# A token's number written to DRAM as 32 bytes in place of 4, in a routed two-expert layer

## The chip, the cores and the metric

The kernel runs on one core of a Trainium2 chip. The metric is the device time of one execution in microseconds; lower is better.

## What is computed

The input is 8 sequences of 1024 tokens with 512 features, 8192 tokens in all. A layer norm, an attention-like block (three 512x512 projections, a running sum along each sequence, a gated second block) and a residual come first, then a second layer norm and a mixture of experts in which each token is multiplied by the matrices of its two best experts out of 8.

```python
def _L0_ffn_ref(hidden_states, weight, bias, router_weight, router_bias):
    flat = hidden_states.reshape(b * s, h)
    logits = flat @ router_weight.T + router_bias
    scores = jax.nn.softmax(logits, axis=-1)
    _, topk_idx = jax.lax.top_k(scores, K)
    y = jnp.einsum('th,ehk->tek', flat, weight) + bias[None]
    sel = jnp.take_along_axis(y, topk_idx[:, :, None], axis=1)
    out = sel.sum(axis=1).reshape(b, s, h)
    return out
x = x + _L0_attn_ref(_layernorm(x, axis=-1), L0_attn_w_qkv, L0_attn_w_swiglu, L0_attn_w_out)
x = x + _L0_ffn_ref(_layernorm(x, axis=-1), L0_ffn_weight, L0_ffn_bias, L0_ffn_router_weight, L0_ffn_router_bias)
```

## The kernel before

Since the two chosen experts' outputs are only added, the kernel adds the two experts' weights instead: 8 experts make 28 pairs (`NP`), and each pair's summed matrix lies in DRAM (`pair_weights`, written by the units `unit_load`, `unit_add`, `unit_hi`, `unit_lo`, `unit_store` during the first part). Every token then belongs to one pair.

**Token tiles.** The first part is a loop of 64 tiles `i` of 128 tokens (about 19.5 us each), written out by hand for each engine and linked by semaphores. Engine queues are in order. Its last piece gives the router's logits of a tile.

**Routing.** After every eighth tile (`BLK`) VectorE's `route(b)` finds each token's pair, and its position in that pair's stretch of a table `token_scratch` in DRAM: 28 stretches of `STRIDE` = 10240 places. GpSimd's `place(t)` then writes the 128 token numbers of tile `t` (the SBUF tile `tok`, column `t`) to the places in `pot`: one indirect DMA of 128 writes, and 64 of them in all. The places that no token takes must hold the number 8192 (one past the last token, which later DMAs skip), so SyncE fills the whole table first, from the tile `zt` (columns of `XGA`), in `load_consts`; `dix0` counts those fills.

**Pair tiles.** The second part is a loop over 91 tiles `J` of 128 tokens that all belong to one pair: 20 (`EARLY`) made of the tokens of the first 48 token tiles, and 71 (`LATE`). VectorE's `table(late)` decides which stretch each tile is. GpSimd's `read_ids(late)` then reads one row of the table (128 places) for each of these tiles, 20 rows early and 71 rows late, into `idi`, one row per SBUF partition. VectorE casts them to floats (`idf`, line 1130), TensorE transposes them (`ids`, line 1464), and VectorE casts them to `idx` (line 1134), by whose columns GpSimd gathers a tile's tokens from DRAM (`gather`, line 468) and later scatters its output (`scatter`, line 473).

**Where the late read stands.** Its row list is made while the pair tiles run. GpSimd issues `read_ids(1)` in its loop at J = 12; VectorE's instruction that waits for it stands in its queue at J = 15, ahead of `xb(15)` and `ya(15)` (`ya` adds the residual and frees a PSUM bank); TensorE's `ids(1)` stands at J = 16 (`IT_J`), ahead of `mm(16)`, the matmuls of that tile. GpSimd's `gather(20)`, the first late tile, follows VectorE's line 1134.

```python
                if J == IT_J:
                    ids(1)
                mm(J)
```

SyncE's queue holds the loads of tokens, the units' loads and stores, and in the second part `load_pair(t)`: up to 2 MB of a pair's weights for tile `t`, skipped by a condition where they are already in SBUF.

Of the kernel before, what the change touches and what calls it, by code (L numbers as in the profile page):

```python
# [5 lines left out]
T = 64  # L6
H = 512
E = 8
NP = E * (E - 1) // 2
# [3 lines left out]
EARLY = 20  # L13
LATE = T + NP - 1 - EARLY
STRIDE = 10240
ROW = 528
LN_EPS = 1e-05
RMS_EPS = 1.1920929e-07
Q1 = 1.0 + RMS_EPS
Q0 = LN_EPS * RMS_EPS  # L20
MAGIC = 12582912.0
# [4 lines left out]
def build_program(nc, x, xt, wq, wk, wv, wu, wg, wo, wm, bm, wr, br, consts, out):  # L26
    f32, f32r = mybir.dt.float32, mybir.dt.float32r
    bf16, u32, i32 = mybir.dt.bfloat16, mybir.dt.uint32, mybir.dt.int32
# [5 lines left out]
    NJ = EARLY + LATE  # L34
    Z = T - 1
    EB = NB - 3
    ET = BLK * (EB + 1)
# [8 lines left out]

    x1d = nc.dram_tensor("x1_scratch", [T * 128, ROW], f32).ap()
    x1v = x1d.rearrange("(t p) h -> t p h", p=128)
    pwd = nc.dram_tensor("pair_weights", [NP + 1, 128, 4096], f32).ap()
    pbd = nc.dram_tensor("pair_biases", [NP + 1, H], f32).ap()  # L50
    ixd = nc.dram_tensor("token_scratch", [NP * STRIDE, 1], i32).ap()
    ixr = ixd.rearrange("(r c) o -> r (c o)", c=128)

    ctx = ExitStack()
    with ctx:
        def sb(name, shape, dt=f32):
            return ctx.enter_context(nc.sbuf_tensor(name, shape, dt))
# [8 lines left out]
        def blk(n, m=1):  # L66
            at = n * 512 + (32 if n >= 18 else 0)
            return B[:, at:at + m * 512]
# [11 lines left out]
        UA = blk(20, 4)  # L80
        UB = [blk(24), blk(25)]
        SU = [blk(26), blk(27)]
        tab = sb("tab", [128, 3 * NJ + 256])
        idx = tab[:, 0:NJ].bitcast(u32)
        tc, tw = [tab[0:1, (1 + n) * NJ:(2 + n) * NJ].bitcast(i32) for n in range(2)]
        idi = tab[0:LATE, 3 * NJ:3 * NJ + 128].bitcast(i32)
        idf = tab[0:LATE, 3 * NJ + 128:3 * NJ + 256]
        XGA = sb("XGA", [128, 2 * ROW])
        zt = XGA[:, 0:448].bitcast(i32)
        XG = [XGA[:, n * ROW:(n + 1) * ROW] for n in range(2)]  # L90
        XG += [B[:, 20 * 512 + 32 + n * ROW:20 * 512 + 32 + (n + 1) * ROW] for n in range(5)]
        XG += [B[:, 12 * 512 + n * ROW:12 * 512 + (n + 1) * ROW] for n in range(3)]
# [7 lines left out]
        def w3(slot, part, k, lo=0, n=512):  # L100
# [10 lines left out]
        LT = sb("LT", [2 * E, 128])  # L111
        revf = sb("revf", [128, E])
        seg = sb("seg", [128, NP * BLK], bf16)
        tok = sb("tok", [128, T], i32)
        trib = sb("trib", [128, 128], bf16)
        oneb = sb("oneb", [128, 128], bf16)
        q80 = sb("q80", [128, NP], bf16)
# [42 lines left out]
        s = {n: sem("s_" + n) for n in (  # L160
# [3 lines left out]
            "Km Vm Qm TW TKV TQ Gm Um HT Om XR LG LTT RM TT IT GT MM").split()}  # L164
# [4 lines left out]
        SETUP = 7  # L169
        dix0 = sem("d_ix0")  # L170
# [6 lines left out]
        dscat = [sem(f"d_scat{n}") for n in range(2)]  # L177
# [40 lines left out]
        def sync_program(e):  # L218
# [17 lines left out]
                    e.dma_start(home[c].rearrange("p (k n) -> p k n", k=4), src).then_inc(dw[c], 16)  # L236

            def load_consts():
                e.wait_ge(s["setup"], SETUP)
                for n in range(5):  # L240
                    e.dma_start(ixd.rearrange("(n p j) o -> n p (j o)", n=5, p=128)[n], zt).then_inc(dix0, 16)
                for o, i_ in ((wrs[:, :, :], wr.rearrange("(k p) e -> p k e", p=128)),
                              (brc[0:E, :], br.rearrange("(e a) -> e a", a=1)),
                              (trib[:, :], consts["tri"]), (oneb[:, :], consts["oneb"]), (revf[:, :], consts["rev"]),
                              (seg[:, :], consts["seg"]), (tok[:, :], consts["tok"]), (q80[:, :], consts["q80"]),
                              (qrow[:, :], consts["qrow"]), (qnum[:, :], consts["qnum"]), (jcol[:, :], consts["jcol"])):
                    e.dma_start(o, i_).then_inc(dconst[1], 16)

            def store(i):
                e.wait_ge(s["x1"], i + 1)  # L250
# [74 lines left out]
            for i in range(T):  # L325
                if i + 3 < T:
                    load_x(i + 3)
                if i + 2 < T:
                    load_xt(i + 2)
                if i == 0:  # L330
                    load_consts()
                if i >= 2:
                    store(i - 2)
                if i == 2:
                    pair_bias_load()
                for u in units(i - 2):
                    unit_store(u)
                if i == 3:
                    pair_bias_store()
                for u in units(i + 1):  # L340
                    unit_load(u)
                if i == Z - 1:
                    e.wait_ge(s["rt"], tab_done[0])
                    for u in range(NU - 4, NU):
                        e.wait_ge(dust[u % 4], nth(u, 4))
                    e.wait_ge(dpbs, 16)
                    e.wait_ge(s["xx"], T)
                    load_run(0)
                    load_run(1)
# [20 lines left out]
        def pool_program(p):  # L370
# [64 lines left out]
            def place(t):  # L435
                if t % BLK == 0:
                    p.wait_ge(s["rt"], placed[t // BLK])
                if t == 0:
                    p.wait_ge(dix0, 80)
                    p.wait_ge(dconst[1], 176)  # L440
                p.indirect_dma_start(ixd, bass.IndirectOffsetOnAxis(ap=pot[:, t:t + 1], axis=0),
                                     tok[:, t:t + 1], None).then_inc(dscat[t // (ET)], 16)

            def read_ids(late):
                lo, nj = (ET, LATE) if late else (0, EARLY)
                hi = T if late else ET
                p.wait_ge(dscat[late], 16 * (hi - lo))
                p.wait_ge(s["rt"], rows_made[late])
                p.indirect_dma_start(idi[0:nj, :], None, ixr,
                                     bass.IndirectOffsetOnAxis(ap=rowi[0:nj, 0:1], axis=0)).then_inc(did[late], 16)  # L450

            def gather(J):
# [262 lines left out]
        def vector_program(v):  # L715
# [247 lines left out]
            def table(late):  # L963

                f, end, beg, c, ge, gb, hold = [rtmp[:, k * 32:k * 32 + NP] for k in range(7)]
# [6 lines left out]
                j0, nj = (EARLY, LATE) if late else (0, EARLY)  # L972
# [12 lines left out]
                if late:  # L985

                    ready()
                    v.scalar_tensor_tensor(out=f, in0=f, scalar=MAGIC, in1=tkn[:, :],
                                           op0=ALU.add, op1=ALU.subtract).then_inc(s["rt"], 1)
                    yield  # L990
                    ready()
                    v.tensor_scalar(f, f, 1.0, None, ALU.max).then_inc(s["rt"], 1)
                    yield
                    ready()
                    v.tensor_reduce(col, f, AX.X, ALU.add).then_inc(s["rt"], 1)
                    yield
                    ready()
                    v.scalar_tensor_tensor(out=f, in0=runq[:, :], scalar=col, in1=f,
                                           op0=ALU.is_gt, op1=ALU.add).then_inc(s["rt"], 1)
                    yield  # L1000

                    ready()
                    v.wait_ge(s["bef"], 1)
                    v.tensor_tensor(before, before, other(f), ALU.mult).then_inc(s["rt"], 1)
                    yield
                    ready()
                    v.tensor_reduce(end, before, AX.X, ALU.add).then_inc(s["rt"], 1)
                    yield
                else:
                    ready()  # L1010
                    v.tensor_scalar(f, f, MAGIC, MAGIC, ALU.add, ALU.subtract).then_inc(s["rt"], 1)
                    yield

                    v.wait_ge(dix0, 80)
                    ready()
                    v.scalar_tensor_tensor(out=c, in0=f, scalar=32.0, in1=qnum[:, :],
                                           op0=ALU.mult, op1=ALU.subtract).then_inc(s["rt"], 1)
                    yield
                    ready()
                    v.tensor_tensor(before, other(c), of(c), ALU.is_ge).then_inc(s["rt"], 1)  # L1020
                    yield
                    ready()
                    v.tensor_reduce(place_, before, AX.X, ALU.add).then_inc(s["rt"], 1)
                    yield
                    ready()
                    v.tensor_tensor(before, before, other(f), ALU.mult).then_inc(s["rt"], 1)
                    yield
                    ready()
                    v.tensor_reduce(end, before, AX.X, ALU.add).then_inc(s["rt"], 1)
                    yield  # L1030
# [96 lines left out]
                yield "table"  # L1127
                ready()
                v.wait_ge(did[late], 16)
                v.tensor_copy(idf[0:nj, :], idi[0:nj, :]).then_inc(s["rt"], 1)  # L1130
                yield "ids"
                ready()
                v.wait_ge(s["IT"], 1 + late)
# [514 lines left out]
```

## Time and profile before

| what | value |
|---|---|
| median of 3 runs | 1641.19 us (1640.24 to 1642.75) |
| the profiled execution's own time | 1646.27 us |
| its span on the core | 1644.4 us |
| TensorE (PE) busy | 1580.5 us, 96% of the span |
| VectorE, GpSimd, ScalarE busy | 1213.7, 996.4, 569.9 us |
| TensorE's mean granted clock | 0.99 |

The profile is one execution. Its own time is 5.1 us above the median, so a difference worked out in it is added to the median. PE is TensorE's matmuls, DVE is VectorE, ACT is ScalarE, POOL is GpSimd and SP is SyncE. L449 is line 449 of the kernel. An issue of a DMA on POOL is counted as busy while POOL makes its descriptors; the DMA lands later.

### The profile page before, as it was taken

The numbers are of one execution on the slowest core, as the hardware profiler recorded it, in microseconds if no ns is written. First come the engines' busy times: TensorE is split into PE (matmuls) and PEld (weight loads), VectorE is DVE, ScalarE is ACT, GpSimd is POOL, SyncE is SP. The second block draws the span as 40 slices with busy tenths as digits, with TensorE's granted clock in tenths as the row PEclk, the third lists the DMA queues.
The fourth block names the chain that finished last, engine by engine and source line by source line (L and its number), as shares of the span: only waits on it lengthen the run. The fifth ranks groups of instructions, "written<-read, shape, count | busy, mean of one in ns | idle before, by whom it ended". The sixth has DMA issues, their size and how long they took to land.

```text
span 1644.4 us, 27374 instructions
## 1 busy us (share of the span) xinstructions
PE 1580.5 (96%) x7987; PEld 1287.6 (78%) x7987; DVE 1213.7 (74%) x2436; ACT 569.9 (35%) x1088; POOL 996.4 (61%) x1253
## 2 busy tenths in 40 slices
PE   8899999999999999999999999999999867999998
PEld 5788888888888888888888888878888656777776
DVE  7777778877877787778778877897886654556555
ACT  4333333333333333333333333333333313333332
POOL 2546665676677667665766686557654365556563
PEclk9999999999999999999999999999999988999999
DMA  7122333333333343333433343333435496599885
GB/s 233 48 92 91 128 136 124 125 131 136 117 116 117 116 160 129 126 128 119 142 116 116 116 147 135 125 113 135 144 117 184 135 306 212 170 379 346 295 296 186
DMA packets 135387, 258.57 MB, mean 157 GB/s; under 512 B 18519, under 2 KB 19297, under 8 KB 135242
## 3 DMA queue, kind: packets, MB, share of 16 engines
q1 hardware_dynamic: 118442, 222.62, 39.2%
q0 software_dynamic: 16800, 34.21, 6.2%
q8 instruction: 68, 1.11, 0.3%
q14 instruction: 77, 0.63, 0.1%
HBM read 321.00 MB, written 101.11 MB: 257 GB/s over the span
## 4 chain that ended last, share of the span: by engine, by line
PE 84%; DVE 3%; issue 3%; another core or an unknown queue 2%; DMA 2%; SPq 2%; ACT 1%; DVEq 0%; POOL 0%; POOLq 0%; ACTq 0%
PE pU L1348 4%; PE pG L1348 3%; PE pK L1348 3%; PE pV L1348 3%; PE pG L1350 3%; PE pK L1350 3%; PE pO L1350 3%; PE pO L1348 3%; PE pO L1349 3%; PE pK L1349 3%; PE pG L1349 3%; PE pV L1349 3%; PE pV L1350 3%; PE pQ L1349 3%; PE pQ L1348 3%; PE pQ L1350 3%
## 5 line engine op out<-in xcount | busy, mean ns | idle before, releaser
L784 DVE RECIPROCAL B<-B 128x512 f32<-128x512 f32 x64 | 214.6, 3353 | 2.2
L388 POOL TENSOR_SCALAR sa<-ss,hinv,ep 128x1 f32<-128x1 f32 x128 | 44.1, 345 | 240.1 <-ACT B L576 239.6
L402 POOL TENSOR_TENSOR F<-B,F 128x512 fp32r<-128x512 f32 x64 | 82.5, 1289 | 140.2 <-ACT F L598 140.2
L473 POOL DMA_INDIRECT out_dram<-B,tab x91 | 95.9, 1054 | 116.2 <-DVE B L866 85.6
L812 DVE SCALAR_TENSOR_TENSOR B<-B,nm,pO 128x512 f32<-128x512 f32 x64 | 47.8, 747 | 148.3 <-PE pO L1350 148.3
L433 POOL TENSOR_TENSOR R<-B,R 128x512 fp32r<-128x512 f32 x112 | 142.3, 1290 | 0.0
L428 POOL TENSOR_TENSOR B<-B 128x512 f32<-128x512 f32 x112 | 141.5, 1287 | 0.0
L1348 PE MATMUL pK<-R,F 128*128 128x512 f32 x256 | 107.0, 418 | 2.0 <-DVE F L744 2.0
L1348 PE MATMUL pG<-R,F 128*128 128x512 f32 x256 | 106.4, 416 | 1.5 <-POOL F L402 1.4
L1348 PE MATMUL pU<-R,F 128*128 128x512 f32 x256 | 106.4, 416 | 0.0
L1348 PE MATMUL pV<-R,F 128*128 128x512 f32 x256 | 101.5, 396 | 1.5 <-DVE B L758 1.5
L1348 PE MATMUL pO<-R,F 128*128 128x512 f32 x256 | 99.9, 390 | 2.2 <-DVE F L804 2.2
L1350 PE MATMUL pK<-R,F 128*128 128x512 f32 x256 | 101.0, 394 | 0.0
L1348 PE MATMUL pQ<-R,F 128*128 128x512 f32 x256 | 100.0, 391 | 0.9 <-DVE R L738 0.9
L1350 PE MATMUL pG<-R,F 128*128 128x512 f32 x256 | 100.9, 394 | 0.0
L1349 PE MATMUL pK<-R,F 128*128 128x512 f32 x256 | 100.6, 393 | 0.0
L1350 PE MATMUL pU<-R,F 128*128 128x512 f32 x256 | 100.3, 392 | 0.0
L1349 PE MATMUL pU<-R,F 128*128 128x512 f32 x256 | 100.2, 391 | 0.0
L1349 PE MATMUL pG<-R,F 128*128 128x512 f32 x256 | 99.9, 390 | 0.0
L1350 PE MATMUL pO<-R,F 128*128 128x512 f32 x256 | 99.8, 390 | 0.0
L1349 PE MATMUL pV<-R,F 128*128 128x512 f32 x256 | 99.8, 390 | 0.0
L1350 PE MATMUL pV<-R,F 128*128 128x512 f32 x256 | 99.7, 390 | 0.0
(256 smaller groups left out, 4540.7 us busy)
## 6 DMA issues: line engine op xcount, KB each, us to landing
R<-pair_weights SPq DMA_DIRECT2D x93, 2048.0 KB, 12.1
pair_weights<-R SPq DMA_DIRECT2D x112, 512.0 KB, 3.9
B<-in_wm SPq DMA_DIRECT2D x112, 256.0 KB
B<-pair_biases SPq DMA_DIRECT2D x93, 256.0 KB, 13.8
x_scratch<-B SPq DMA_DIRECT2D x64, 264.0 KB
B<-in_x SPq DMA_DIRECT2D x64, 256.0 KB
B<-in_xt SPq DMA_DIRECT2D x32, 256.0 KB
XTB<-in_xt SPq DMA_DIRECT2D x32, 256.0 KB
```

The lines of the kernel that those rows point to most:

```text
L388: p.tensor_scalar(sa[:, r, j:j + 1], ss[:, r, j:j + 1], hinv[:, 0:1], ep[:, r:r + 1], ALU.mult, ALU.add).then_inc(s[f"ra{j}"], 1)
L402: p.tensor_tensor(fr(3)[0], DD, fr(2)[1], ALU.subtract).then_inc(s["yl"], 1)
L428: p.tensor_tensor(SU[u % 2], UA[:, k * 512:(k + 1) * 512], UB[u % 2], ALU.add).then_inc(s["ua"], 1)
L433: p.tensor_tensor(lo, SU[u % 2], hi.bitcast(f32), ALU.subtract).then_inc(s["ul"], 1)
L473: p.indirect_dma_start(od, bass.IndirectOffsetOnAxis(ap=idx[:, J:J + 1], axis=0), YO[J % 4], None, bounds_check=T * 128 - 1, oob_is_err=Fa ...
L784: v.reciprocal(DD, DD).then_inc(s["rec"], 1)
L812: v.scalar_tensor_tensor(out=X1[i % 2], in0=XX[i % 4], scalar=nm[:, r:r + 1], in1=pO[:, :], op0=ALU.subtract, op1=ALU.add).then_inc(s["x1" ...
L1348: pe.matmul(bank[:, :], th, w3(slot, 0, k), start=(k == 0), stop=False)
L1349: pe.matmul(bank[:, :], th, w3(slot, 1, k), start=False, stop=False)
L1350: ins = pe.matmul(bank[:, :], tl, w3(slot, 0, k), start=False, stop=(k == 3))
```

## The change

Each place of the table becomes 8 words wide (`WIDE`). A token's number is written with the 7 words that stand behind it in `tok`, so each of the 128 writes of a `place` carries 32 bytes; only word 0 of a place is used. The table grows from 1.15 MB to 9.2 MB, so it takes 40 fills of the same size in place of 5; they leave `load_consts` and are issued four at a time in token tiles 1 to 10. `read_ids` reads rows of 4096 bytes in place of 512, the early ones into `XGA` and the late ones into two blocks of `B`, and VectorE's cast picks every eighth word.

```diff
+WIDE = 8
+FILLS = 5 * WIDE
-    ixd = nc.dram_tensor("token_scratch", [NP * STRIDE, 1], i32).ap()
+    ixd = nc.dram_tensor("token_scratch", [NP * STRIDE, WIDE], i32).ap()
...
-        idi = tab[0:LATE, 3 * NJ:3 * NJ + 128].bitcast(i32)
-        idf = tab[0:LATE, 3 * NJ + 128:3 * NJ + 256]
+        idf = tab[0:LATE, 3 * NJ:3 * NJ + 128]
...
+        idi = [XGA[0:EARLY, 0:128 * WIDE].bitcast(i32), blk(18, 2)[0:LATE, :].bitcast(i32)]
...
-        tok = sb("tok", [128, T], i32)
+        tok = sb("tok", [128, T + WIDE - 1], i32)
...
             def load_consts():
-                e.wait_ge(s["setup"], SETUP)
-                for n in range(5):
-                    e.dma_start(ixd.rearrange("(n p j) o -> n p (j o)", n=5, p=128)[n], zt).then_inc(dix0, 16)
...
+            def fill(n):
+                if n == 0:
+                    e.wait_ge(s["setup"], SETUP)
+                e.dma_start(ixd.rearrange("(n p j) o -> n p (j o)", n=FILLS, p=128)[n], zt).then_inc(dix0, 16)
...
                 if i == 0:
                     load_consts()
+                for n in range(4 * i - 4, 4 * i):
+                    if 0 <= n < FILLS:
+                        fill(n)
                 if i >= 2:
                     store(i - 2)
...
                 p.indirect_dma_start(ixd, bass.IndirectOffsetOnAxis(ap=pot[:, t:t + 1], axis=0),
-                                     tok[:, t:t + 1], None).then_inc(dscat[t // (ET)], 16)
+                                     tok[:, t:t + WIDE], None).then_inc(dscat[t // (ET)], 16)
...
-                p.indirect_dma_start(idi[0:nj, :], None, ixr,
+                p.indirect_dma_start(idi[late], None, ixr,
...
-                v.tensor_copy(idf[0:nj, :], idi[0:nj, :]).then_inc(s["rt"], 1)
+                v.tensor_copy(idf[0:nj, :], idi[late].rearrange("p (c o) -> p c o", o=WIDE)[:, :, 0]).then_inc(s["rt"], 1)
```

SyncE's queue around tile 0 and tile 1, before. `wrs` to `jcol` are the constants of the routing, `in_x` and `in_xt` the tokens' loads:

```order
L227 DMA B<-in_xt 128x512
L241 DMA token_scratch<-XGA 128x448 x5
L247 DMA wrs<-in_wr 128x4x8
L247 DMA brc<-in_br 8x1
L247 DMA trib<-c_tri 128x128
...
L222 DMA B<-in_x 128x512
L227 DMA XTB<-in_xt 128x512
L222 DMA B<-in_x 128x512
L227 DMA B<-in_xt 128x512
L252 DMA x_scratch<-B 128x528
```

The same place in the changed kernel:

```order
L229 DMA B<-in_xt 128x512
L246 DMA wrs<-in_wr 128x4x8
L246 DMA brc<-in_br 8x1
L246 DMA trib<-c_tri 128x128
...
L224 DMA B<-in_x 128x512
L229 DMA XTB<-in_xt 128x512
L251 DMA token_scratch<-XGA 128x448 x4
L224 DMA B<-in_x 128x512
L229 DMA B<-in_xt 128x512
L251 DMA token_scratch<-XGA 128x448 x4
L256 DMA x_scratch<-B 128x528
```

The five fills ahead of the constants are gone, and four stand behind the two token loads of each of the tiles 1 to 10, ahead of that tile's store.

GpSimd's queue around the late read, before; `out_dram` is a `scatter` and `x_scratch` a `gather`:

```order
L441 DMA token_scratch<-tok,pot 286720x1 x4
L468 DMA B<-x_scratch,tab 128x528
L473 DMA out_dram<-B,tab 8192x512 x2
L449 DMA tab<-token_scratch,rowi 71x128
L473 DMA out_dram<-B,tab 8192x512 x4
L468 DMA XGA<-x_scratch,tab 128x528 x2
```

And in the changed kernel:

```order
L448 DMA token_scratch<-tok,pot 286720x8 x4
L475 DMA B<-x_scratch,tab 128x528
L480 DMA out_dram<-B,tab 8192x512 x2
L456 DMA B<-token_scratch,rowi 71x1024
L480 DMA out_dram<-B,tab 8192x512 x4
L475 DMA XGA<-x_scratch,tab 128x528 x2
```

No instruction moved here; the writes are 8 words wide, and the read takes 71 rows of 1024 words in place of 128.

## Rows read from the trace of the kernel before

**Rows 1.** The page: busy time, and the span in 40 slices

```profile
PE 1580.5 (96%) x7987; PEld 1287.6 (78%) x7987; DVE 1213.7 (74%) x2436; ACT 569.9 (35%) x1088; POOL 996.4 (61%) x1253
PE   8899999999999999999999999999999867999998
```

**Rows 2.** Busy time by engine in two stretches (us, count), granted clock, DMA share

```profile
60.00:240.00 180.00, 180.00 (x926) 149.35 (x925) 131.98 (x264) 62.62 (x126) 99.67 (x142) 1.00 0.29 100
1420.00:1640.00 220.00, 209.34 (x1007) 165.98 (x1005) 129.64 (x189) 79.92 (x123) 125.02 (x119) 1.00 0.84 302
```

**Rows 3.** PE's waits, 1300 to 1420 (total, times, longest); timeline behind two gaps

```profile
PE pG L1332 <- ACT B L641: 8.9, 2, 6.1
PE pG L1332 <- DVE F L840: 6.4, 1, 6.4
...
1383.56 1.12 PE L1332 MATMUL pG<-ident,B 128*128 128x128 f32 x4 [2.76 <-ACT B L641]
...
1398.38 0.66 PE L1332 MATMUL pU<-ident,B 128*128 128x128 f32 x4 [3.49 <-ACT B L641]
```

**Rows 4.** The two reads of the table by line, and time from issue to landing

```profile
L449 POOL DMA_INDIRECT tab<-token_scratch,rowi x2: 1058/1452/1847, 1153.0 to 1361.3; - x2
DMA to landing us min/median/max: 5.5/6.9/8.3
L1130 DVE CAST tab<-tab x2: 206/215/224, 1159.6 to 1369.7; 20x128 f32<-20x128 int32 x1, 71x128 f32<-71x128 int32 x1
```

**Rows 5.** Timeline of the late routing's steps: start, us, what, idle before

```profile
1345.98 0.16 DVE L1111 TENSOR_TENSOR rowi<-rtmp,jcol 128x1 uint32<-128x1 f32 x1
...
1346.39 0.22 PE L1456 MATMUL pX<-ident,rtmp 71*1 71x71 f32 x1 [2.33 <-DVE rowi L1111]
...
1361.26 1.85 POOL L449 DMA_INDIRECT tab<-token_scratch,rowi  x1 [0.30 <-DMA token_scratch<-tok,pot]
1369.67 0.22 DVE L1130 CAST tab<-tab 71x128 f32<-71x128 int32 x1
1371.35 0.23 PE L1464 MATMUL pX<-ident,tab 71*128 71x71 f32 x1
1373.95 1.05 POOL L468 DMA_INDIRECT XGA<-x_scratch,tab  x1 [0.34 <-issue]
```

**Rows 6.** DMA packets, first of 1366.3 to 1368.3, then of 1157.0 to 1157.8

```profile
DMA packets 420, 0.61 MB, mean 307 GB/s; under 512 B 148, under 2 KB 148, under 8 KB 420
q0 software_dynamic: 174, 0.11, 25.0%
...
DMA packets 156, 0.25 MB, mean 312 GB/s; under 512 B 29, under 2 KB 39, under 8 KB 156
q0 software_dynamic: 26, 0.01, 4.7%
```

**Rows 7.** DMA, 1365.8 to 1366.3, then 1366.3 to 1373.5

```profile
DMA packets 97, 0.20 MB, mean 397 GB/s; under 512 B 0, under 2 KB 0, under 8 KB 97
...
DMA packets 1299, 2.60 MB, mean 361 GB/s; under 512 B 224, under 2 KB 224, under 8 KB 1299
q1 hardware_dynamic: 914, 1.81, 70.3%
```

**Rows 8.** The stretch behind one of PE's gaps, columns as in Rows 2

```profile
1359.80:1362.80 3.00, 2.94 (x9) 2.43 (x10) 2.29 (x5) 1.30 (x3) 2.54 (x2) 0.52 0.78 157
```

**Rows 9.** Fills and writes of the table by line (ns min/median/max)

```profile
L241 SPq DMA_DIRECT2D token_scratch<-XGA x5: 447/473/822, 27.9 to 30.3; - x5
L441 POOL DMA_INDIRECT token_scratch<-tok,pot x64: 954/969/1672, 325.9 to 1352.6; - x64
```

**Rows 10.** What SP waited for, 20 to 220; a token load and its first reader

```profile
SPq L251 <- POOL B L412: 111.3, 8, 16.5
73.44 0.37 SPq L222 DMA_DIRECT2D B<-in_x  x1
96.93 0.68 DVE L722 BATCH_NORM_STATS2 bst<-B 128x6 f32<-128x512 f32 x1
```

More of the change, by code:

```diff
@@ L82, in build_program @@
         SU = [blk(26), blk(27)]
-        tab = sb("tab", [128, 3 * NJ + 256])
+        tab = sb("tab", [128, 3 * NJ + 128])
         idx = tab[:, 0:NJ].bitcast(u32)
         tc, tw = [tab[0:1, (1 + n) * NJ:(2 + n) * NJ].bitcast(i32) for n in range(2)]
-        idi = tab[0:LATE, 3 * NJ:3 * NJ + 128].bitcast(i32)
-        idf = tab[0:LATE, 3 * NJ + 128:3 * NJ + 256]
+        idf = tab[0:LATE, 3 * NJ:3 * NJ + 128]
         XGA = sb("XGA", [128, 2 * ROW])
         zt = XGA[:, 0:448].bitcast(i32)
+        idi = [XGA[0:EARLY, 0:128 * WIDE].bitcast(i32), blk(18, 2)[0:LATE, :].bitcast(i32)]
         XG = [XGA[:, n * ROW:(n + 1) * ROW] for n in range(2)]
@@ L438, in place @@
                 if t == 0:
-                    p.wait_ge(dix0, 80)
+                    p.wait_ge(dix0, 16 * FILLS)
                     p.wait_ge(dconst[1], 176)
                 p.indirect_dma_start(ixd, bass.IndirectOffsetOnAxis(ap=pot[:, t:t + 1], axis=0),
-                                     tok[:, t:t + 1], None).then_inc(dscat[t // (ET)], 16)
+                                     tok[:, t:t + WIDE], None).then_inc(dscat[t // (ET)], 16)
             def read_ids(late):
@@ L1012, in table @@
                     yield
-                    v.wait_ge(dix0, 80)
+                    v.wait_ge(dix0, 16 * FILLS)
                     ready()
@@ L1628 @@
         "seg": give("c_seg", seg.reshape(128, NP * BLK).astype(bf)),
-        "tok": give("c_tok", (ar[:, None] + 128 * np.arange(T)[None, :]).astype(np.int32)),
+        "tok": give("c_tok", (ar[:, None] + 128 * np.arange(T + WIDE - 1)[None, :]).astype(np.int32)),
         "q80": give("c_q80", np.tile(STRIDE // 128 * q, (128, 1)).astype(bf)),
```

## The prediction

> **What bounds the kernel now.** I read the page first. TensorE is busy 96% of the span, and in the 40 slices it falls below nine tenths only at the two ends and in slices 32 to 34 [rows 1]. So whatever is added must show there or make a new hole. I then asked for two long stretches: from 60 to 240 us TensorE is busy for all 180 us at full clock, with the DMA engines at 29%; from 1420 to 1640 it is busy for 209 of 220 us, with the DMA engines at 84% [rows 2]. Work that TensorE misses in the second part is thus not caught up later; a hole there moves the end. Third, TensorE's waits around the thin slices: between 1300 and 1420 its two costliest groups are 8.9 us on ScalarE and 6.4 on VectorE [rows 3]. That is the stretch of the late routing, where the table is written and read back.
>
> The chain I follow is this: the read of 71 rows, VectorE's cast, TensorE's transposes, VectorE's second cast, the first late gather. The read is issued at 1361.26; two reads took 5.5 and 8.3 us to land [rows 4]. The 8.3 must be the late one: the early one, issued at 1153.0, had its cast at 1159.6, before 8.3 us were over. So the late read lands at 1369.56, and the cast that waits for it starts at 1369.67 [rows 5]. There is no slack on VectorE: it came to this instruction about when the data did. TensorE came to its transpose at 1371.35, and the cast had ended at 1369.89; TensorE's slack is 1.5 us at most, and 1.2 if I keep 0.25 us for the step from one engine to the other (VectorE's row list ended at 1346.14, and TensorE, which waited for it, started at 1346.39 [rows 5]).
>
> **The change, part by part.**
>
> *Fills.* Five become 40, each a median 0.47 us on SyncE [rows 9]. Per tile 1 to 10 that is four issues, 1.9 us of SyncE, and 4 x 229 KB = 0.92 MB, which at the 397 GB/s of a full stretch [rows 7] is 2.3 us of all DMA engines. What is queued behind them on SyncE is the tile's store and the units' loads and stores. SyncE spent 111 us of 20 to 220 us waiting for GpSimd ahead of the stores [rows 10], so 19 us more of issues lie in that. A token load of 73.44 is first read at 96.93, 23 us later [rows 10], against 2.3 us of fills ahead of a load at worst. I cost it at nothing; TensorE's full tiles and the 29% DMA share [rows 2] are the cover. Without it, it would be ten times 2.3, 23 us. The five fills gone from tile 0 free 2.9 us of SyncE ahead of constants that are first used tiles later: nothing.
>
> *Writes.* The 64 indirect writes keep their 128 descriptors. GpSimd's 0.97 us each [rows 9] is descriptor work, so it stays. Data grow from 0.5 to 4 KB per DMA: nothing. The last was issued at 1352.6, and POOL's read comes 8.7 us later, behind a gather and two scatters, with 0.30 us before it put down to the landing [rows 5, 9], as much as POOL shows before its DMAs anyway. A bound below: had the writes to be waited for, faster writes could give at most that 0.3.
>
> *The early read.* 20 rows of 4 KB. In the program TensorE takes it up only at its own fixed place in a later part of that stretch, which has no gap in rows 1; seven more KB on a busy engine are 0.3 us by the rate below. Nothing.
>
> *The late read.* This is the term. 71 rows grow from 512 to 4096 bytes, 36.4 to 290.8 KB. On all 16 engines that is 0.7 us at 397 GB/s, inside the 1.2 us of slack. On one engine it is another matter, so I asked how the read was spread. In the stretch in which it runs, there are 148 packets under 512 B, all of 174 but 26 of the software queue's; at the early read of 20 rows that queue has 26 packets, and ten packets of all queues are between 512 B and 2 KB [rows 6], which is two rows of 512 B on each of ten engines. If the 71 rows were shared out in the same way, there would be some 16 packets of data and 16 of completion. Instead some 130 more small ones came: I read them as something tiny that the other engines do for each row, while the data go through one. Landing speaks for it too. Late minus early is 2.8 us; 0.79 of it is POOL making descriptors (1.85 against 1.06 us [rows 4]); the rest, 2.0 us, is for 26 KB more in total, or 35 KB more on the busiest engine if 20 rows use ten engines and 71 use one. One engine moves 397 / 16 = 24.8 GB/s [rows 7], so 35 KB is 1.4 us, and 0.6 is left for sharing that engine with the weight loads.
>
> The Trainium skill ("DMA: Bandwidth & Descriptors", section "Why a DMA increments its semaphore by 16 and not by 1") says that a DMA is split over the largest number of engines up to 16 that divides its slowest dimension; 71 is prime, so that is one engine, and 20 gives ten. By that rule, the trace agrees. The same section names an exception in which GpSimd's direct copies spread unequal shares; by that the sum would be near nothing.
>
> So, on one engine: 290.8 KB at 24.8 GB/s is 11.7 us, where 36.4 KB was 1.5: 10.2 more. The hardware queue shares the engine: between 1366.3 and 1373.5 it takes 70.3% of 7.2 us, 5.1 us of every engine [rows 7], then it is idle (weights for later tiles wait for tiles not yet multiplied). The old read paid 0.6 of this; the new one, which outlasts it, pays all: 4.5 more. Together the landing moves by 14.7 us, to 1384.3. The bounds: 9 us if the queues share better than I think, 21 if the read gets only half an engine throughout (290.8 KB at 12.4 is 23.5, less 2.1).
>
> Then what waits. VectorE stands at the cast with `xb(15)` and `ya(15)` behind it. TensorE finishes `mm(15)` and stands at `ids(1)` from 1371.35 on. Cast: 0.1 us after landing, 0.22 us long [rows 5] (every eighth word; no row has that, the same cast of packed words is the nearest, and I add nothing, with 0.3 as an upper bound), 0.25 to TensorE: 1384.9. **TensorE idles 13.5 us.** Behind a gap the clock falls: after the gap that ended at 1359.86, three microseconds ran at 0.52 of full clock, about the lower of the two levels (1.2 of 2.4 GHz) [rows 8]. That costs half of 3, **1.4 us**. The first late gather is issued 2.6 us behind the transposes [rows 5], and TensorE has tiles 16 to 19 to multiply before it wants that one; both move together, so no further wait.
>
> Given back: two gaps stand 10 to 25 us behind the new one, of 2.76 and 3.49 us [rows 3]. After 13 us of standstill the weight loads and scatters are all done, so part may vanish. Nothing names their cause, so I take **2 us** of 0 to 9 (both, and the slow clock behind them).
>
> Sum: 13.5 + 1.4 - 2 = **+12.9 us**. The profiled execution has 1646.27; it would show 1659. Against the median 1641.19 it is **1654**.
>
> **The rivals.**
>
> *The read spreads over 15 or 16 engines.* Speaks for it: 71 rows are five for each of 15 engines, 20 KB and 0.8 us at 24.8 GB/s. Against it: the small packets of rows 6. Landing moves by under 1.2 us, TensorE's slack takes it. 1641, chance 0.09. The exception in the Trainium skill's "DMA: Bandwidth & Descriptors" would be this case.
>
> *The read is worse than a full engine*, half of one throughout, because scatters and their own stores share the ring. TensorE idles 20 us: 1662 and more, chance 0.10.
>
> *Faster: the 4-byte writes were in the way.* The eight late `place` DMAs are issued from 1341 to 1353, and TensorE's 6.4 us gap ends at 1359.86. If sub-word writes hold the software queue and 32 bytes do not, this gap and its slow clock go: -7.8. Against it, GpSimd and the DMA engines show nothing slow on those writes. It decides only if the read's cost stays under 7.8, so with the read spread: 1634 to 1638. Chance 0.05. The Trainium skill ("DMA: Bandwidth & Descriptors", section "Specifications") puts the bound below which a write becomes read-modify-write at 512 B; by that 32 bytes would change nothing. No row here tests it.
>
> *The fills are not hidden*, and cost 0.3 to 0.8 us in each of ten tiles while the read is spread: 1645 to 1649. Chance 0.03.
>
> **How the numbers follow.** Forecast (one engine, +8 to +19 alone, 1649 to 1660) 0.73; the others as above. About 0.2%, 3.3 us, is what a measurement of this kernel can tell from no change. Slower: 0.73 + 0.10 + 0.03, so 0.86. Same: 0.09. Faster: 0.05. The range of 1645 to 1662 holds the forecast and the fills' case, and the lower edge of the half-engine one, and leaves out the rest, some 0.2.
>
> **What would show it.** The late read's DMA takes about 23 us from issue to landing; VectorE's cast starts near 1384; TensorE has one new gap of 12 to 15 us ahead of the transpose of the late rows, with some 3 us at half clock behind it; tiles from 60 to 240 us stay full with the DMA share up by about 0.1; the writes stay at 0.97 us. If the read lands in under 11 us, the prediction is wrong at its root; if it lands as said and TensorE's gap is short, I have the order of waits wrong; if the total differs with both right, the given-back term is.

## The result, and the profile after

| | before | after |
|---|---|---|
| median of 11 runs, us | 1642.75 | 1654.28 |
| the profiled execution, us | 1646.27 | 1654.93 |
| its span, us | 1644.4 | 1653.1 |

The ratio is 1.0071, with a 95% interval of 1.0053 to 1.0090: 11.7 us slower (8.7 to 14.8). One of the 11 runs of before took 3923 us; nothing on record says why, and it is left out of the ratio. The profiled execution of before is in the upper part of its runs, so the two spans alone differ by less, 8.7 us.

I read the page of the changed kernel against [rows 1]. Its PE slices:

```profile
PE 1578.0 (95%) x7987; PEld 1290.0 (78%) x7987; DVE 1214.4 (73%) x2436; ACT 570.4 (35%) x1088; POOL 994.1 (60%) x1253
PE   8899999999999999999999999999999765999998
```

The engines' work is the same to 0.3%. The hole of slices 32 to 34 was 8, 6, 7 tenths and is 7, 6, 5. One wait is new, 13.8 us of TensorE on VectorE's cast. The two next to it among the waits of PE from 1300 to 1440 us (total, times, longest; all lines of the kernel are seven further down than before, so L1471 is the transpose that was L1464):

```profile
PE pG L1339 <- ACT B L648: 11.0, 3, 8.3
PE pG L1339 <- DVE F L847: 6.4, 1, 6.4
```

The second is the 6.4 us of [rows 3], unchanged. The first was 8.9 us in [rows 3]; its longest wait ends at 1325.7 us, before the late read is issued, and is 8.3 us here and 6.1 before. In the ten profiles of this case that gap is between 3.1 and 10.2 us, so its growth is not put down to the change. Next POOL's late read by its line (ns, first and last start), which answers to [rows 4]:

```profile
L456 POOL DMA_INDIRECT B<-token_scratch,rowi x1: 1847/1847/1847, 1361.0 to 1361.0; - x1
```

And the timeline of VectorE and TensorE behind it (start, us, what, idle before), which answers to [rows 5] and the last two lines of [rows 3]:

```profile
1384.96 0.27 DVE L1137 CAST tab<-B 71x128 f32<-71x128 int32 x1 [15.35 <-DMA B<-token_scratch,rowi]
...
1385.29 0.38 PE L1471 MATMUL pX<-ident,tab 71*128 71x71 f32 x1 [13.82 <-DVE tab L1137]
...
1402.72 0.66 PE L1339 MATMUL pU<-ident,B 128*128 128x128 f32 x4 [2.10 <-issue]
1416.11 0.66 PE L1339 MATMUL pG<-ident,B 128*128 128x128 f32 x4 [1.51 <-ACT B L648]
```

The read is issued 0.3 us earlier than before and takes POOL the same 1.85 us. The cast, which starts as soon as the data are there, comes 24.0 us after the issue instead of 8.4. VectorE stands for 15.35 us on the DMA, TensorE for 13.82 us on VectorE. Who carries the read shows in the DMA engines. This is the stretch from 1376.5 to 1384.5, the last 8 us of the read:

```profile
DMA packets 69, 0.21 MB, mean 26 GB/s; under 512 B 1, under 2 KB 1, under 8 KB 69
q0 software_dynamic: 35, 0.14, 4.3%
q1 hardware_dynamic: 34, 0.07, 2.2%
```

26 GB/s is one engine of 16 ([rows 7] gave 24.8 for one), 4.3 + 2.2 = 6.5% is about one sixteenth, and the two queues take turns on it, with 35 and 34 packets. The other fifteen engines are idle, and everybody waits for this one. The small packets of [rows 6] are there as well. This is the whole read, from 1361 to 1385 us:

```profile
DMA packets 3664, 5.69 MB, mean 237 GB/s; under 512 B 1205, under 2 KB 1205, under 8 KB 3664
```

One small packet per row on each of fifteen engines would be 71 x 15 = 1065; the rest belongs to other transfers.

The rest, in windows (columns as in [rows 2]), first the tiles with the fills, then what stands behind the new gap:

```profile
60.00:240.00 180.00, 180.00 (x926) 149.37 (x925) 132.00 (x266) 62.66 (x126) 99.68 (x142) 1.00 0.41 141
1385.20:1390.20 5.00, 4.42 (x11) 3.41 (x12) 2.75 (x6) 0.00 (x0) 2.28 (x2) 0.51 0.15 60
```

The fills raise the DMA share from 0.29 to 0.41 and TensorE is still busy for all 180 us. Behind the gap the granted clock is 0.51 over five microseconds, where it was 0.52 over three in [rows 8]: the same low level, for longer.

### The profile page after: what moved, and what is told of

Same layout as the page of the kernel before. It is cut to its first block, busy times and chain, and to the rows that moved or that the text cites. A ratio compares the mean times of both kernels' runs of the same rounds, so it can differ in the third digit from the quotient of the medians.

```text
span 1653.1 us, 27409 instructions
## 1 busy us (share of the span) xinstructions
PE 1578.0 (95%) x7987; PEld 1290.0 (78%) x7987; DVE 1214.4 (73%) x2436; ACT 570.4 (35%) x1088; POOL 994.1 (60%) x1253
## 4 chain that ended last, share of the span: by engine, by line
PE 86%; DVE 4%; DMA 2%; issue 2%; another core or an unknown queue 2%; SPq 1%; ACT 0%; DVEq 0%; POOL 0%; POOLq 0%; ACTq 0%
PE pU L1355 4%; PE pK L1355 3%; PE pG L1355 3%; PE pV L1355 3%; PE pG L1357 3%; PE pK L1357 3%; PE pO L1357 3%; PE pO L1355 3%; PE pO L1356 3%; PE pK L1356 3%; PE pG L1356 3%; PE pV L1356 3%; PE pV L1357 3%; PE pQ L1357 3%; PE pQ L1356 3%; PE pQ L1355 3%
## 6 DMA issues: line engine op xcount, KB each, us to landing
R<-pair_weights SPq DMA_DIRECT2D x93, 2048.0 KB, 11.7
```

## The experiments

My theory was that the 71 rows go through one DMA engine, and that the whole loss comes from this. The rivals were that it is the bytes, however they are spread; that the wider writes or the fills carry part of it; and that something fixed comes with wide rows. Each kernel was compared with the kernel before, on the same chip, and its ratio is to that.

**1. Nine more rows in the late read.** Nobody uses the rows 71 to 79; they only make the number 80.

```diff
-        idi = [XGA[0:EARLY, 0:128 * WIDE].bitcast(i32), blk(18, 2)[0:LATE, :].bitcast(i32)]
+        idi = [XGA[0:EARLY, 0:128 * WIDE].bitcast(i32), blk(18, 2)[0:80, :].bitcast(i32)]
...
-                                     bass.IndirectOffsetOnAxis(ap=rowi[0:nj, 0:1], axis=0)).then_inc(did[late], 16)
+                                     bass.IndirectOffsetOnAxis(ap=rowi[0:80 if late else nj, 0:1], axis=0)).then_inc(did[late], 16)
...
-                v.tensor_copy(idf[0:nj, :], idi[late].rearrange("p (c o) -> p c o", o=WIDE)[:, :, 0]).then_inc(s["rt"], 1)
+                v.tensor_copy(idf[0:nj, :], idi[late][0:nj, :].rearrange("p (c o) -> p c o", o=WIDE)[:, :, 0]).then_inc(s["rt"], 1)
```

> The changed kernel with 80 rows in place of 71 in the late read (the nine more are rows that nobody uses). Theory (71 rows go through one DMA engine, 80 are shared over 16): five rows of 4 KB per engine, 20 KB, under 1 us; the read lands 5.5 to 7 us after issue in place of 23, VectorE's and TensorE's waits of 15 and 14 us go, the time is 1639 to 1645, no change against before. Rival 1 (it is the bytes, however they are spread): 80 rows are no cheaper than 71, 1654 or a little more. Rival 2 (wider writes or the fills carry the cost): the read lands sooner but the time stays above 1650.

Measured: ratio 0.9995 (0.9982 to 1.0009). The lines of its read and of its cast, and the packets from 1361 to 1371 us:

```profile
L456 POOL DMA_INDIRECT B<-token_scratch,rowi x1: 951/951/951, 1361.1 to 1361.1; - x1
...
L1137 DVE CAST tab<-B x1: 298/298/298, 1370.8 to 1370.8; 71x128 f32<-71x128 int32 x1
...
DMA packets 1497, 3.43 MB, mean 343 GB/s; under 512 B 85, under 2 KB 85, under 8 KB 1497
```

The cast, 9.7 us behind the late read's issue, starts without a wait. This trace does not say when within the 9.7 us the read landed; experiment 7 has the same read, and there it took 8.0 us, more than the 5.5 to 7 expected. No engine waits for the read any more, the small packets are gone (85 where there were 1205), and the whole loss is gone, though the read moves 13% more bytes. Both rivals fall: the bytes as such are not the loss, and the wide writes and the 40 fills, which this kernel keeps, cost nothing that these runs can tell. POOL also needs half the time for 80 rows that it needs for 71.

**2. The same in the kernel before.** Places of 4 bytes, and 80 rows in place of 71.

```diff
-        idi = tab[0:LATE, 3 * NJ:3 * NJ + 128].bitcast(i32)
+        idi = tab[0:80, 3 * NJ:3 * NJ + 128].bitcast(i32)
...
-                p.indirect_dma_start(idi[0:nj, :], None, ixr,
-                                     bass.IndirectOffsetOnAxis(ap=rowi[0:nj, 0:1], axis=0)).then_inc(did[late], 16)
+                p.indirect_dma_start(idi[0:80 if late else nj, :], None, ixr,
+                                     bass.IndirectOffsetOnAxis(ap=rowi[0:80 if late else nj, 0:1], axis=0)).then_inc(did[late], 16)
```

> The kernel before (4-byte places) with 80 rows in the late read. Theory: the read lands at 5.5 to 6.5 us after issue in place of 8.3, but TensorE gets to its transpose at the same time as before, so the time is that of before within 0.2% (1640 to 1645). Rival (the old read was already a wait on the path to the end): 2 us faster or more.

Measured: ratio 0.9989 (0.9975 to 1.0003). The two reads now land in 5.2 and 5.6 us, and POOL's part of the late one is 0.95 us. But POOL stands for 3.81 us before it issues the read, and this wait is put down to the landing of the writes:

```profile
DMA to landing us min/median/max: 5.2/5.4/5.6
...
1360.84 0.95 POOL L449 DMA_INDIRECT tab<-token_scratch,rowi  x1 [3.81 <-DMA token_scratch<-tok,pot]
```

Since the interval reached 0.25% below no change, the same kernel was run once more:

> The kernel before with 80 rows in the late read, once more, since its first interval reached from 0.25% faster to no change. Theory (TensorE's own order sets when it reaches the transpose): 0.998 to 1.001 of before. Rival (a shorter read helps a little): 0.9975 or lower, and the interval leaves out 1.

Measured: 0.9990 (0.9974 to 1.0007). Twice 0.1% faster and twice not clear of no change. It is 2 us by the medians and 4 at most, and whether anything is gained over the kernel before stays open. In this second profile the cast starts 7.75 us after the issue and has waited 0.4 us for the read, so 80 rows do not always land in 5.2 us; POOL waits 0.95 us for the writes. The read of before was just short enough for TensorE not to wait for it.

The wait for the writes is one that the prediction put at 0.3 us at most. The profiles of all three kernels with 4-byte places put it down to the writes' landing (0.30, 3.81 and 0.95 us), and none of the seven with wider places does. That would fit writes that land later when their places are 4 bytes apart, but no experiment was made on it. It costs no time that these runs can tell: TensorE reached its transpose without a wait in all three, and the kernel with 80 rows and wide places (0.9995) is no faster than this one.

**3. 72 rows.** As experiment 1 with 72 in place of 80.

> The changed kernel with 72 rows in the late read. Theory with the rule of divisors (the largest number up to 16 that divides the rows): 12 engines of 6 rows, 24 KB each, 1 us; as with 80 rows, 1639 to 1645. Rival (only multiples of 16 are shared, the rest go through one engine): as with 71 rows, 1654 to 1656 and a gap of 14 us.

Measured: ratio 1.0012 (0.9997 to 1.0027).

```profile
L456 POOL DMA_INDIRECT B<-token_scratch,rowi x1: 977/977/977, 1358.9 to 1358.9; - x1
```

The cast starts at 1367.4, 8.5 us behind the issue, without a wait. One row more than 71 does it. Not only multiples of 16 are shared out. By the rule of divisors in the Trainium skill ("DMA: Bandwidth & Descriptors", section "Why a DMA increments its semaphore by 16 and not by 1") 72 rows would use 12 engines; the runs agree, but do not count the engines.

**4. 79 rows.** As experiment 1 with 79, the other prime in reach. One run, with a profile.

> The changed kernel with 79 rows in the late read (eight more rows that nobody uses; 79 is prime, as 71 is). Theory (one engine again, which the read shares with the weight loads): 33 KB more on that engine, 1.3 us at a full engine and 1.8 at the 18 GB/s that the read had in the changed kernel's last 8 us; VectorE's wait for the landing goes from 15.3 to 16.5 to 17.5 us. Rival (what the runs with 72 and 80 rows shortened was something else about having more rows than tiles): the wait shrinks, as there.

Measured: 1655.84 us, one run. VectorE waits 16.4 us where the changed kernel's waited 15.35, and TensorE 14.87:

```profile
1385.09 0.38 PE L1471 MATMUL pX<-ident,tab 71*128 71x71 f32 x1 [14.87 <-DVE tab L1137]
```

The wait grew by 1.05 us, but it also depends on when VectorE gets there. From the read's issue (1358.98) to the cast (1384.77) it is 25.8 us, where the changed kernel had 24.0: 1.8 us more for 33 KB, which is the 18 GB/s of the changed kernel's last 8 us. With 72 and 80 rows the wait is gone and with 79 it is longer, so it is not the size of the row count. Divisors explain all four counts. So would multiples of eight; against that speak the ten packets of two rows each that the early read of 20 rows had in [rows 6].

**5. Half the width.** `WIDE = 4`: rows of 2048 bytes, 20 fills, still 71 rows.

```diff
-WIDE = 8
+WIDE = 4
...
-        idi = [XGA[0:EARLY, 0:128 * WIDE].bitcast(i32), blk(18, 2)[0:LATE, :].bitcast(i32)]
+        idi = [XGA[0:EARLY, 0:128 * WIDE].bitcast(i32), blk(18, 2)[0:LATE, 0:128 * WIDE].bitcast(i32)]
```

> The changed kernel with places of 16 bytes in place of 32 (rows of 2048 bytes, 20 fills in tiles 1 to 5), still 71 rows. Theory: 145 KB on one engine is 5.9 us in place of 11.7, and 4.5 us for sharing stay; landing some 8 us later than before, TensorE's new gap 6 to 8 us in place of 13.8, and less is given back behind it than in the wide case if the two gaps of 2.8 and 3.5 us need the long standstill to vanish; time 1646 to 1651. Rival (a fixed cost that comes with rows wider than 512 bytes, or with the strided cast): the gap stays at 13 to 14 us, 1654.

Measured: 1643.13 us, under the 1646 to 1651 expected; ratio 1.0020 (1.0004 to 1.0037), and a gap of 2.3 us only:

```profile
DMA to landing us min/median/max: 6.3/9.5/12.8
...
1371.28 0.34 PE L1471 MATMUL pX<-ident,tab 71*128 71x71 f32 x1 [2.30 <-DVE tab L1137]
```

The late read is the 12.8. The rival (a fixed cost) falls, but I missed the size. Landing came 12.8 us after issue, 4.5 later than in the kernel before. The 109 KB more at 24.8 GB/s are 4.4, so nothing more was paid for sharing than in the kernel before, where I had put 4.5 us more. TensorE also came to its transpose later after the read's issue than before, so it had more slack. In this execution the hardware queue was done early. From 1363 to 1370.5 us, the last part of the read, it had 29.5% of the engines, 2.2 us of each:

```profile
q1 hardware_dynamic: 428, 0.81, 29.5%
```

The same line of the changed kernel, from 1366 to 1376 us, where it is 7.2 us of each:

```profile
q1 hardware_dynamic: 1317, 2.58, 72.3%
```

By these two traces, what sharing costs depends on how many weight loads are out when the read starts, and that is not the read's own property.

**6. Narrow writes into wide places.** The changed kernel with only the write undone: 4 bytes at every eighth word.

```diff
+    ixw = ixd.rearrange("r (o u) -> (r o) u", u=1)
...
-                p.indirect_dma_start(ixd, bass.IndirectOffsetOnAxis(ap=pot[:, t:t + 1], axis=0),
-                                     tok[:, t:t + WIDE], None).then_inc(dscat[t // (ET)], 16)
+                p.indirect_dma_start(ixw, bass.IndirectOffsetOnAxis(ap=pot[:, t:t + 1], axis=0),
+                                     tok[:, t:t + 1], None).then_inc(dscat[t // (ET)], 16)
...
-                v.tensor_copy(pot[:, b * n:(b + 1) * n], row).then_inc(s["rt"], 1)
+                v.tensor_scalar(pot[:, b * n:(b + 1) * n], row, float(WIDE), None, ALU.mult).then_inc(s["rt"], 1)
```

> The changed kernel, with its wide places, its 40 fills and its read of 71 rows, but the number is written as 4 bytes again, at every eighth word (VectorE multiplies the place by 8). Theory (the width of the writes does nothing): as the changed kernel, 10 to 13 us above before, VectorE's wait 14 to 17 us. Rival (4-byte writes hold the queue): 3 us or more above the changed kernel, and GpSimd's issues of the writes, or the reads behind them, take longer.

Measured: ratio 1.0088 (1.0057 to 1.0118), as the changed kernel's 1.0071. POOL's issues of the writes:

```profile
L449 POOL DMA_INDIRECT token_scratch<-tok,pot x64: 957/972/1449, 326.0 to 1352.2; - x64
```

They take 0.97 us, as in [rows 9]. VectorE's wait for the read is 11.9 us, under the 14 to 17 expected, and TensorE's 10.4. From 1366 to 1376 us the hardware queue had 35.0% of the engines, where it had 72.3% in the changed kernel, so the read had more of its engine to itself. The width of the writes does nothing to the time that these runs can tell. This kernel's places are still 32 bytes apart, so it does not test 4-byte writes side by side; experiments 1 and 2 compare those, with 80 rows in both.

**7. All fills in tile 0.** Experiment 1's kernel with the fills not spread.

```diff
-                for n in range(4 * i - 4, 4 * i):
-                    if 0 <= n < FILLS:
-                        fill(n)
+                for n in (range(FILLS) if i == 0 else ()):
+                    if 0 <= n < FILLS:
+                        fill(n)
```

> The kernel with wide places and 80 rows in the late read, and with all 40 fills issued in tile 0 behind the constants in place of four in each of the tiles 1 to 10. Theory (spread out, the fills are hidden by what SyncE waits for anyway; together they are 18.8 us of SyncE and 23 us of all DMA engines ahead of the token loads of tiles 4 and 3): the load of tile 4, issued at 42 us before, moves to about 57 us and lands at 63; its reader was due at about 50 to 60 us, so TensorE gets a gap of 3 to 12 us before 100 us: 1643 to 1652. Rival (the fills are free wherever they stand): as r80_wide, within 0.2% of before.

Measured: ratio 0.9995 (0.9978 to 1.0011); the rival was right. From 40 to 60 us the DMA engines are full (share 1.00, the last but one column; 0.18 in the kernel before):

```profile
40.00:60.00 20.00, 15.28 (x72) 12.13 (x73) 16.84 (x34) 7.64 (x15) 15.38 (x22) 1.00 1.00 375
```

The load of token tile 4, behind the fills, moves from 42.33 to 59.43 us, and its first reader on VectorE has to wait for it:

```profile
62.90 0.70 DVE L729 BATCH_NORM_STATS2 bst<-B 128x6 f32<-128x512 f32 x1 [3.40 <-DMA B<-in_x]
```

In the kernel before that reader started at 58.30. So far my expectation held, and it goes no further: TensorE is busy for all of 60 to 240 us. I put this down to these statistics being made nearly two tiles ahead of the matmuls that need them. So the 23 us that I named as the price of the fills without their cover is not paid even with all of them in one place.

This profile also has the landing of both reads of the table, 20 and 80 rows:

```profile
DMA to landing us min/median/max: 7.0/7.5/8.0
```

The late one is the 8.0, and VectorE waited 0.4 us for it. A read of 80 rows beside the weight loads can take as long as the 8.3 us of the old read of 71 narrow rows.

## Why the prediction was right

**What bounds it.** Right. The second part could not catch up: the ratio moved by nearly the whole of the new gap.

**Fills, writes, the early read: nothing.** Right for the time, by experiment 1, which keeps all three and has the time of before, and by 6 and 7. The price named for uncovered fills was too high (experiment 7), and the bound of 0.3 us on what POOL could wait for narrow writes was too low: it waited 3.81 us in experiment 2. The early read landed in 5.6 us, against 5.5.

**One engine.** Right, and shown four ways: the last 8 us of the read run at one engine's rate, 72 and 80 rows remove the loss, 79 rows bring it back, and the small packets are there with 71 rows and gone with 80. The small packets of [rows 6] were the good evidence. The other one, that 2.8 us between two landings speak for one engine, is weak: the landing of the late read of 80 rows differs by over 2 us between experiments 2 and 7.

**The size of the delay.** Forecast 14.7 us later (10.2 of bytes and 4.5 of sharing), measured 15.6 (24.0 - 8.4 from issue to cast). The bytes' 10.2 leave 5.4 for sharing in that execution. This is an uncertain term: experiment 5 paid none of it, and experiment 6 waited 3.4 us less. In the changed kernel the two queues alternate packet by packet on the one engine, the read's 4 KB against the loads' 2 KB, so the read had 0.14 MB in 8 us, 18 GB/s. I counted the sharing as over when the other engines' loads were done, by 1373.5; on the engine of the read the loads' share was still running at 1384.5, since the read held it back too.

**TensorE's gap.** Forecast 13.5 us from the order of waits (VectorE's cast at tile 15, TensorE's transposes at tile 16), measured 13.82.

**The clock.** Forecast 1.4 us, too little. The stretch behind the gap ran at 0.51 for five microseconds, with TensorE busy for 4.42 of them, and half of that is 2.2 us. The forecast took the three microseconds of a shorter gap as fixed, and they are not: in experiment 5 the clock was at 0.50 for the five microseconds from 1372 to 1377, behind a gap of only 2.3 us.

**Given back.** Forecast 2 us. The gaps of 2.76 and 3.49 us in [rows 3] have become 2.10 and 1.51, so 2.6 us by these two. What causes them is open: the kernels of experiments 1 and 7 have two of 1.4 to 2.7 us there too, while TensorE does not wait for the read. More is given back than these two gaps: from the transposes to the end of the span it is 273.1 us before and 267.8 in the changed kernel. But the five profiles of experiments 1, 2, 3 and 7, in which TensorE does not wait for the read either, have 265.1 to 267.6, so the profile of before is the slow one there, and this pair of profiles does not measure the term.

**The sum.** 12.9 us forecast, 11.7 measured (8.7 to 14.8). With the gap's 13.8 and the clock's 2.2 the measured time leaves 4.3 us as given back, 1.2 to 7.3 by its interval. The gap is shown; that the sum came within 1.2 us of the median is in part luck, since the clock and the given-back term were both put too low by this reckoning, and the two offset each other.

**The rivals.** The read spread over 15 or 16 engines: it would have been 1641, and experiment 1 shows that case made true. 4-byte writes in the way: the gap of 6.36 us that should have vanished is 6.36 us in the changed kernel, and experiment 6 finds no difference. That gap is 2.9 to 6.4 us in the ten profiles, with both widths; what makes it was not tried.

## What to carry to other kernels

Look at the number of rows of an indirect DMA before you make its rows longer: with 71 and with 79, both prime, the data went through one engine, and every added byte cost what sixteen would if they were shared out. Rows that nobody needs, up to 72 or 80, were free here. Small packets that appear beside such a DMA in the software queue are the sign.

A transfer that is not waited for can still have no slack: before you call it hidden, compare its landing with the start of its reader, not with the idle time that the profile puts down to it, which was none.

Do not read a small term from one pair of profiles: compare it with profiles of other kernels that are the same in that stretch.

## What the runs showed of the hardware

- POOL's time for the same indirect read depends on how it is shared out, not only on its rows: 1.85 us for 71 rows, 2.02 for 79, but 0.98 for 72 and 0.95 for 80.
- A slow DMA engine holds back the other queue's transfers as well: in the 8 us to 1384.5, with the other fifteen engines done, the weight loads' share on that engine was still running, with 34 packets of 2 KB.
- With 71 rows of 4 KB on one engine, 1205 packets under 512 B went with the read; with 80 rows 85.
- The cast that picks every eighth word on 71 partitions took 0.27 us after a wait and 0.30 without one, where packed words took 0.22.
- 20 us of DMA at a share of 1.00, from 40 to 60 us (375 GB/s), did not delay the kernel.
